# A four-layer graph network on one core: the node sweep written out for all 98 groups, the edge passes reordered

### What is the reference?

```python
h = relu(layernorm(x)); x = x + L0(h)   # edge attention: q[src], k[dst], softmax over all edges,
                                        # sum of v[dst]*attn by src, then Wo, bo
h = relu(layernorm(x)); x = x + L1(h)   # e = mlp([h[src], h[dst]]); agg = segment_sum(e, dst)
                                        # h + mlp([h, agg])
h = relu(layernorm(x)); x = x + L2(h)   # softmax weights per dst, weighted sum of h[src], unit norm,
                                        # added to h, two products, layer norm with gamma, beta
h = relu(layernorm(x)); x = x + L3(h)   # mean of h[src] by dst; [h, mean] @ W_out.T + b_out
```

### What does the change do?

The hardware loop is gone: every engine's slots are written out for all groups. In `p0` the normalization and the transposes move to an earlier slot, and two steps of the maxima table are shifted. The buffers `y` are gone: ACT writes each group's sums into the group's own rows of `rows_val` or `rows_dst`. `l2` and `l3` issue 9 and 10 groups of gathers ahead of the first scatter in place of 6 and 7, and spread the rest one by one over the same 19 and 18 gaps; for `l1` the rule gives the order of before. The sweep's buffers leave out the edge rows of the last 5 groups (`LATE`), so its first loads wait for 20 of the 25 scatter groups of `l3`; loads of `sum_mean` and the adding DMAs of POOL still wait for all.

```diff
-        def slots(engine, slot, last, first=1):
+        def slots(slot, last):
...
-            for s in range(first * R):
-                slot(straight(s), Group(s, s % R, s // 4, s // R))
-            with engine.Fori(first, TURNS) as i:
-                for j in range(R):
-                    def g(lag, j=j):
-                        return Group(i * R + (j - lag), (j - lag) % R, i * (R // 4) + (j - lag) // 4,
-                                     i + (j - lag) // R)
-                    slot(g, g(0))
-            for s in range(TURNS * R, last + 1):
+            for s in range(last + 1):
                 slot(straight(s), Group(s, s % R, s // 4, s // R))
...
+        LATE = 5
+        cap = (CH - U * LATE) * C
...
-            hold(*l3.due("scat", 64 * G))
+            hold(*l3.due("scat", 64 * (G - LATE)))
...
+                    if n.number == 0:
+                        hold(*l3.due("scat", 64 * G))
...
-            for ph, zero, rows_in, target, width, lead in ((l1, s_zero[1], gather1, S1, C, 4),
-                                                           (l2, s_zero[2], gather2, S2, AW, 6),
-                                                           (l3, s_zero[3], gather3, S3, C, 7)):
...
+            for ph, zero, one_in, per, target, sums, width, first, gaps in (
+                    (l1, s_zero[1], gather1, 2 * U, S1, RD, C, 4, 21), (l2, s_zero[2], gather2, U, S2, RV, AW, 9, 19),
+                    (l3, s_zero[3], gather3, U, S3, RD, C, 10, 18)):
+                done = 0
+                for g in range(-1, G):
+                    if g >= 0:
...
+                        scatter(ph, g, target, sums, width)
+                    goal = min(per * G, per * first + per * (G - first) * (g + 1) // gaps)
+                    for k in range(done, goal):
+                        one_in(k)
+                    done = goal
...
-            def put_y(ph, g, b):
+            def put_y(ph, g, sums, b):
                 act.wait_ge(*ph.due("y", g + 1))
-                if g >= 2:
-                    act.wait_ge(*ph.due("scat", 64 * (g - 1)))
-                cp(y[g % 2][:, :, 0:C], bank(b)).then_inc(ph["ysb"], 1)
+                cp(rows_at(sums, g), bank(b)).then_inc(ph["ysb"], 1)
... p0 on ACT
                 if b is not None:
-                    act.wait_ge(*p0.due("rs", b + 1))
-                    norm_relu(wA, rows_at(RS, b), mv, 0)
                     act.wait_ge(*p0.due("oh", b + 1))
                     act.activation(oh16, oh, ACT.Copy, scale=ABSENT).then_inc(p0["oh16s"], 1)
...
+                if a is not None:
+                    if a > 0:
+                        act.wait_ge(*p0.due("xT", a))
+                    act.wait_ge(*p0.due("rs", a + 1))
+                    norm_relu(wA, rows_at(RS, a), mv, 0)
... p0 on PE
                 kvq(0)
                 kvq(1)
+                if b is not None:
+                    pe.wait_ge(*p0.due("xn", b + 1))
+                    transposes(0, wA)
+                    transposes(1, wB, p0["xT"])
                 tab(0)
                 kvq(2)
                 tab(1)
                 kvq(3)
-                if b is not None:
-                    pe.wait_ge(*p0.due("xn", b + 1))
-                    transposes(0, wA)
-                    transposes(1, wB, p0["xT"])
                 tab(2)
                 tab(3)
...
-            v.wait_ge(*l3.due("scat", 64 * G))
+            v.wait_ge(*l3.due("scat", 64 * (G - LATE)))
```

More of the change, by code:

```diff
@@ L151, in build_gnn @@
         rr = sb("rr", [P, U])
-        ar_y, ar_far = 0, U * P
-        ar_sc = 2 * U * AW
+        ar_oh, ar_far = 0, U * P
+        ar_sc = ar_far + TF // 2
         ar_tab = ar_sc + CH * H
@@ L176, in cut @@
             return t if len(shape) == 1 else t.rearrange("p (a b) -> p a b", b=shape[1])
-        y = [cut(ar_y + k * U * AW, U, AW) for k in range(2)]
-        oh = cut(ar_y, U, P)
+        oh = cut(ar_oh, U, P)
         far_row = cut(ar_far, TF, dt=bf16)[0:1, :]
@@ L323, in build_gnn @@
         R = 8
-        TURNS = NG // R
-        assert TURNS > 2
         D_COUNTS = dict(s2=8, x1=8, s3=8, h1=2, xn4=2, h2=2, hT1=2, hT2=2, hT4=2, u1=2, u2=2,
                         o=4, s1=4, squares=1)
-        rows = [t[:, :, :].rearrange("p c f -> p (c f)")[:, 0:CH * C] for t in (RS, RD, RV)]
-        cap = CH * C
+        LATE = 5
+        cap = (CH - U * LATE) * C
+        rows = [t[:, :, :].rearrange("p c f -> p (c f)")[:, 0:cap] for t in (RS, RD, RV)]
         spot = 0
@@ L337, in place @@
                 w *= n
-            if cap < 24 * U * C:
+            if cap < 16 * U * C:
                 t = sb(f"d_{name}", [P, *shape])
@@ L372, in from_number @@
             def from_number(self, least):
-                return not isinstance(self.number, int) or self.number >= least
+                return self.number >= least
         def B(name, n):
             return bufs[name][n.residue % D_COUNTS[name]]
-        def slots(engine, slot, last, first=1):
+        def slots(slot, last):
             def straight(s):
@@ L472, in _ @@
                         fill(k, g)
-            hold(*l3.due("scat", 64 * G))
+            hold(*l3.due("scat", 64 * (G - LATE)))
             def base_of(n):
-                return bases[n.number] if isinstance(n.number, int) else n.number * ROWS
+                return bases[n.number]
             def fetch(n):
@@ L495, in keep @@
                     hold(d_out[n.residue % 4], n.quarter * 16)
-                if isinstance(n.number, int) and n.number == NG - 1:
+                if n.number == NG - 1:
                     for k in range(4):
@@ L511, in _ @@
             SL = LC + 2
-            slots(sp, sp_slot, NG - 1 + SL, 2)
+            slots(sp_slot, NG - 1 + SL)
             for k in range(4):
@@ L560, in _, with scatter @@
             pool.partition_all_reduce(hall[:, :], hsum[:, :], P, bass.bass_isa.ReduceOp.add).then_inc(sm["allsum"], 1)
-            def scatter(ph, g, table_ap, width):
+            def scatter(ph, g, table_ap, sums, width):
                 hold(*ph.due("ysb", g + 1))
@@ L567, in scatter @@
                 for u in range(U):
-                    pool.indirect_dma_start(out=table_ap, out_offset=at(col_of(idxO, g, u)), in_=y[g % 2][:, u, 0:width],
+                    pool.indirect_dma_start(out=table_ap, out_offset=at(col_of(idxO, g, u)), in_=sums[:, U * g + u, 0:width],
                                             in_offset=None, compute_op=ALU.add).then_inc(ph["scat"], 16)
@@ L573, in _ @@
                 hold(*l0.due("oidx", g + 1))
-                scatter(l0, g, S0, C)
+                scatter(l0, g, S0, RV, C)
             hold(*l0.due("scat", 64 * G))
-            def gather1(g):
-                if g >= 2:
[L579 to L594, removed]
-            for ph, zero, rows_in, target, width, lead in ((l1, s_zero[1], gather1, S1, C, 4),
-                                                           (l2, s_zero[2], gather2, S2, AW, 6),
-                                                           (l3, s_zero[3], gather3, S3, C, 7)):
[L599 to L607, removed]
+            def gather_one(ph, name, g, u, buf, width, table_ap, idx):
+                if u == 0 and g >= 2:
+                    hold(*landed(ph, name, g - 2))
+                pool.indirect_dma_start(out=buf[:, u, 0:width], out_offset=None, in_=table_ap,
+                                        in_offset=at(col_of(idx, g, u))).then_inc(ph[name, g % 4], 16)
@@ new lines, in gather1, with gather2, gather3 @@
+            def gather1(k):
+                g, u = k // (2 * U), k % (2 * U)
+                if u < U:
+                    gather_one(l1, "gs", g, u, rows_at(RV, g), C, S0, srcI)
+                else:
+                    if u == U and g >= 3:
+                        hold(*l1.due("took", g - 2))
+                    gather_one(l1, "gd", g, u - U, gB[g % 3], C, S0, dstI)
+            def gather2(k):
+                gather_one(l2, "gs", k // U, k % U, rows_at(RD, k // U), C, S1, srcI)
+            def gather3(k):
+                gather_one(l3, "gs", k // U, k % U, rows_at(RV, k // U, AW), AW, S2, srcI)
@@ new lines, in _ @@
+            for ph, zero, one_in, per, target, sums, width, first, gaps in (
[4 more added lines that the diff above has]
+                    if g >= 0:
+                        if ph is l1:
+                            hold(*l1.due("oidx", g + 1))
+                        scatter(ph, g, target, sums, width)
[3 more added lines that the diff above has]
+                    done = goal
+                    if g < 0:
+                        hold(zero, 16 * FILLS)
+                assert done == per * G
@@ L624, in _ @@
             PO = LF + 2
-            slots(pool, pool_slot, NG - 1 + PO, 2)
+            slots(pool_slot, NG - 1 + PO)
         @block.scalar
@@ L648, in act_p0, with scaled @@
                 a, b, d = at(0), at(1), at(2)
-                def scaled(u):
-                    act.wait_ge(*p0.due("f1", U * b + u + 1))
```

(81 more changed lines are left out.)

### What did one profiled run look like?

How to read it: one execution, slowest core, us unless ns; L and a number is a source line. 1 busy time by engine, 2 the same in 40 slices (tenths; PEclk the granted TensorE clock), 3 DMA queues, 4 the chain that set the end, 5 groups by cost and what they waited for, 6 DMA issues and landing times.

```text
span 2896.6 us, 39787 instructions
## 1 busy us (share of the span) xinstructions
PE 2218.2 (77%) x9950; PEld 1406.5 (49%) x9950; DVE 2019.9 (70%) x8151; ACT 1543.6 (53%) x4384; POOL 1415.2 (49%) x1209
## 2 busy tenths in 40 slices
PE   3888876552777776555537888399999999999997
PEld 2444433221444444454534444166666666666664
DVE  6888864441666664444426766289999999999996
ACT  2655531111444443222214544289898888888995
POOL 6775005666787887777866887411111111111110
PEclk9888878885998888677768989699999999999997
DMA  6565415535899734567332333457777777777772
GB/s 188 178 179 164 125 52 119 118 58 78 150 147 144 119 57 89 143 158 171 52 39 46 54 52 50 100 156 190 190 180 178 179 187 182 185 181 181 179 188 59
DMA packets 410600, 379.75 MB, mean 131 GB/s; under 512 B 34630, under 2 KB 309817, under 8 KB 410425
## 3 DMA queue, kind: packets, MB, share of 16 engines
q1 hardware_dynamic: 305401, 260.74, 32.1%
q0 software_dynamic: 105024, 117.20, 26.6%
HBM read 195.77 MB, written 182.04 MB: 130 GB/s over the span
## 4 chain that ended last, share of the span: by engine, by line
PE 39%; POOL 21%; issue 13%; DVE 12%; DMA 9%; ACT 5%; POOLq 0%; DVEq 0%; SPq 0%; ACTq 0%
PE pb L1001 7%; PE pb L1031 4%; POOL sum_weighted L568 4%; PE pb L1047 4%; PE pb L853 4%; DMA sum_attention<-area,idxO 3%; POOL sum_mean L568 3%; POOL sum_attention L568 3%; POOL rows_val L538 3%; PE pb L842 3%; POOL rows_dst L538 3%; POOL sum_edge_mlp L568 3%; PE pb L1072 3%; PE pb L1074 2%; PE pb L901 2%
## 5 line engine op out<-in xcount | busy, mean ns | idle before, releaser
L795 ACT ACTIVATE rows_dst<-rows_src,rows_val 128x128 f32<-128x128 f32 x1176 | 472.6, 487 | 1.6 <-DVE rows_val L1496 1.6
L616 POOL DMA_DIRECT2D rows_src<-sum_attention x98 | 84.9, 866 | 536.4 <-DMA rows_src<-in_x 517.6
L633 ACT ACTIVATE area<-pb 128x512 f32<-128x512 f32 (+1 forms) x175 | 88.2, 533 | 407.3 <-DMA sum_attention<-area,idxO 215.3
L621 POOL DMA_DIRECT2D out_x<-rows_dst x98 | 85.6, 874 | 326.8 <-DVE rows_dst L1506 313.1
L1425 DVE BATCH_NORM_STATS2 rows_val<-rows_src 128x6 f32<-128x128 f32 x1176 | 236.5, 277 | 11.0 <-DMA rows_src<-sum_attention 10.8
L1031 PE MATMUL pb<-ident,rows_dst 128*128 128x128 f32 x1176 | 183.8, 280 | 67.3 <-ACT rows_dst L795 44.9
L1001 PE MATMUL pb<-w,rows_dst 128*128 128x256 f32 x784 | 223.6, 408 | 0.0
L568 POOL DMA_INDIRECT sum_attention<-area,idxO x100 | 158.7, 1587 | 121.3 <-DMA sum_attention<-area,idxO 77.9
L636 ACT ACTIVATE sd<-mv,eps 128x4 f32<-128x4 f32 (+1 forms) x125 | 37.0, 296 | 305.7 <-DVE mv L1095 305.7
L845 PE MATMUL pb<-bias_parts,ones 3*128 3x512 bf16 x246 | 99.3, 404 | 123.6 <-ACT hTA L630 114.5
L568 POOL DMA_INDIRECT sum_mean<-area,idxO x100 | 160.2, 1602 | 58.4 <-issue 27.7
(11 more groups left out here) (235 smaller groups left out, 6283.0 us busy)
## 6 DMA issues: line engine op xcount, KB each, us to landing
sum_weighted<-zeros SPq DMA_DIRECT2D x18, 1430.0 KB
rows_src<-sum_weighted SPq DMA_DIRECT2D x98, 260.0 KB, 4.1
sum_attention<-bo_b SPq DMA_DIRECT2D x18, 1408.0 KB
sum_edge_mlp<-zeros SPq DMA_DIRECT2D x18, 1408.0 KB, 7.3
sum_mean<-zeros SPq DMA_DIRECT2D x18, 1408.0 KB, 7.5
rows_src<-in_x SPq DMA_DIRECT2D x98, 256.0 KB, 3.5
rows_dst<-sum_edge_mlp SPq DMA_DIRECT2D x98, 256.0 KB, 3.5
rows_src<-sum_attention POOLq DMA_DIRECT2D x98, 256.0 KB, 4.0
```

The source lines that it names most:

```text
L633: return act.activation(o, i, ACT.Copy)
L795: ins = act.activation(o[:, u, :], i[:, u, :], func, scale=m[:, 2, t:t + 1], bias=m[:, 3, t:t + 1])
```

### What were the times without the change?

| stretch (us) | stage | PE busy of 50 us | DVE | ACT | POOL | granted PE clock |
|---|---|---|---|---|---|---|
| 200 to 250 | `p0` | 44.53 | 41.02 | 30.05 | 37.80 | 0.80 |
| 300 to 350 | `p0` | 43.28 | 40.70 | 29.42 | 0.00 | 0.80 |
| 550 to 600 | `l0` | 29.07 | 21.97 | 5.43 | 31.29 | 0.83 |
| 850 to 900 | `l1` | 39.41 | 34.03 | 21.98 | 39.74 | 0.90 |
| 1250 to 1300 | `l2` | 29.53 | 23.32 | 12.73 | 39.21 | 0.80 |
| 1650 to 1700 | `l3` | 39.36 | 34.91 | 22.64 | 40.38 | 0.90 |
| 1950 to 2000 | sweep, written out | 50.00 | 48.44 | 46.26 | 9.40 | 1.00 |
| 2150 to 2200 | sweep, loop | 47.92 | 45.06 | 43.33 | 7.82 | 0.97 |
| 2750 to 2800 | sweep, loop | 49.91 | 48.40 | 46.25 | 9.37 | 1.00 |

### What did the forecast say?

It took PE to bound the sweep, POOL 700 to 1860 us, and in `p0` saw PE waiting for ACT with DVE close behind. 2894.6 - 18 - 30 - 12 - 7 = 2828, rounded to 2830 us, range 2795 to 2866.

### Did it help?

The kernel now needs 3.0% less time.

The kernel after takes 2807.3 us (median of four runs, 2801.28 to 2809.02), the kernel before 2895.05 us beside it (four runs, 2882.31 to 2902.16). The ratio is 0.9698, with a 95% interval of 0.9661 to 0.9735: 87.7 us less by the medians. The profiled execution took 2806.08 us, its span is 2804.3 us.

What follows compares the result with a forecast made beforehand.

Steps and rivals of the forecast that it cites:

- the first pass: In `p0`, PE's 41.6 us wait for ACT's one-hot copy, three quarters removed by the new order: -30 us.
- the sweep: From about 1900 us, writing out the loop removes nine jumps where DVE idles 17.3 us in all: -18 us.
- a rising clock: In `p0`, PE running without gaps and its granted clock rising from 0.8 would give more; no size given.
- the strongest way to a slower kernel: In the sweep, fetching written-out code stalls 1.5 us in each of 80 groups, costing 120 us: 2950 us; slower, chance 0.04.
- POOL's stretch: From 700 to 1860 us POOL bounds, nearly 40 of 50 us busy; only the head of `l3` gains: -12 us.
- Filling that with gathers: At the head of `l3`, 12 more gathers fill the 15.3 us that the first scatters wait for ACT: -12 us.
- free sum buffers: ACT's long waits for free `y` buffers go, but ACT is off the path there: 0.
- The start of the sweep: Loads are in early, but POOL's adding DMA, for which DVE waits 10.8 us, still follows the last scatter: -7 us.

### Why the direction was right and two of the terms were too small

**The outcome.** The kernel fell from 2895.05 to 2807.3 us. The forecast was 2830 us with a range of 2795 to 2866 us; it summed 67 us, and the profiles show 92.3 us. Two terms make the difference: the first pass (30 us forecast, 52.6 us measured) and the sweep (18 us forecast, 31.6 us measured).

**The main cause, in the first pass, is TensorE's clock.** In the first pass over the edges TensorE waited 41.6 us, once a slot, for ScalarE's copy of the one-hots. The forecast took this wait as what the new order would remove, and counted three quarters. That step failed. TensorE still waits 41.5 us, in two parts a slot with none above 1.0 us, and in 300 us it is busy for 257.48 us where it was busy for 263.16. What went is the half clock behind the long wait. In the kernel before, 15 of 21 waits of 1.4 to 2.6 us were followed by a stretch at 1.2 GHz, in which a pair of matmuls took 1.53 us in place of 0.83, the mean granted clock was 0.82, and VectorE waited 41.3 us of 300 for these matmuls. After the change the clock is 1.00, VectorE waits 3.2 us for them, and with 286.14 of 300 us busy it bounds the pass. The run that shows it leaves the order as it was: eight matmuls more per slot, over all 128 rows, in TensorE's idle stretch brought the clock to 1.00, the first scatter from 432.6 to 385.8 us and the kernel to 2859.93 us beside 2896.18 us (ratio 0.9883, 0.9864 to 0.9903). Eight matmuls of a single row in the same place filled the idle stretch as well but left the clock at 0.85, and brought nothing: first scatter at 424.6 us, 2889.26 us beside 2887.64 us. With the new order alone the first scatter came at 383.2 us, with all changes at 380.0 us. The forecast named a rising clock as a reason for more, without giving it a size. The Trainium skill states on the page "TensorE: Matmul & The Clock Gate", Part 1, that the throttled level is the default and activity releases it; the clock of 0.50 behind most of the long waits, and of 1.00 with the gap filled by full-row matmuls, agree. In the kernel whose gap was filled by one-row matmuls it stayed at 0.85.

**The size of this term varies between profiles.** Kernels that kept the old order and its clock of 0.82 to 0.86 had their first scatter at 421.4 to 432.6 us, so against the 380.0 us of the kernel after the term is 41 to 53 us; the profile of before is at the upper end.

**The sweep: the right place, a turn too cheap.** The forecast read nine idle stretches of VectorE, 17.3 us, as the whole cost of the hardware loop in the node sweep. The nine jumps cost 31.6 us, 3.5 us each on average. TensorE idles about 2 us behind VectorE. Behind three jumps its clock stayed at 1.00, and the four steps from the jump on took 2.3 to 2.5 us more than four in the middle of a turn. Behind six it fell to 0.50, and they took 3.5 to 4.0 us more. With the sweep alone written out its 97 steps took 931.3 us in place of 964.9. With VectorE's part alone written out they took 934.1 us, so it was VectorE's jump. The forecast named as the strongest way to a slower kernel that written-out code would be fetched too slowly. It did not happen: TensorE is busy 800.00 of 800 us.

**The two gains were not independent.** With the new order of the first pass alone, the loop of the same code cost more, 982.8 us for the steps, so that kernel took 2863.7 us and showed less than its first pass had gained. Each of its nine jumps had three instruction packets in place of two, a second stall of VectorE (9.5 us in all) and the half clock behind it. Writing the loop out removed that too: alone the two parts took 35.6 and 23.9 us off, and the whole change 87.7 us. Of the 28.2 us between, 17.9 us (982.8 - 964.9) are what the loop cost more beside the new order. The forecast added its terms as if they were independent. With 24 more semaphore increments ahead of VectorE's loop the steps took 968.0 us without a second stall, so what makes the third packet stays open.

**POOL's stretch: one term about right, one left out.** In the last edge pass, `l3`, POOL waited 15.3 us for ScalarE at its head. Filling that with gathers was put at 12 us, and `l3` fell by 10.3 us. Elsewhere the forecast was zero. The same rule in the pass before it, `l2`, where no such wait stood at the head, cost 4.9 us, while POOL's waits for its own landings grew from 15.4 to 24.2 us; fewer gathers lie between the scatters there. The scatters of the attention pass `l0` took 4.3 us more. The forecast put free sum buffers at nothing, since scatters wait for landings, and `l0` and `l1` show no gain. No run tried these parts by themselves, so their numbers are read from the two traces and their causes are argued.

**The start of the sweep: about right.** The earlier loads were put at 7 us, since POOL's adding DMA still comes after the last scatter. From the last scatter to the sweep's first addition it was 6.1 us; no run tried it by itself.

### What carries over to other kernels?

A wait on TensorE costs what it lasts and, where the granted clock falls behind it, the half-speed stretch that follows: look at the clock in steps of 2 us around a wait before summing it, and prefer several short gaps to a long one (here two a slot of at most 1.0 us left the clock at 1.00, and one of 1.4 to 2.6 us did not). If the order can't be changed, full-row matmuls in the gap may pay: here 192 useless ones made the kernel 36.3 us faster. A hardware loop on an engine of a full pipeline should be charged at the lengthening of the steps around its jump, here 2.3 to 4.0 us for an idle stretch of 1.8 to 2.3 us, not at the idle time of one engine.

### What did the runs show of the hardware that was not expected?

- Matmuls of one row (1x396) in the gap left the granted clock at 0.85, and it fell to 0.50 even in slots without any idle time; as many matmuls of 128 rows (128x384) with about the same length (1.46 against 1.51 us for eight) kept it at 1.00. TensorE's busy time in the gap shows no difference between the two.
- Only VectorE's jump cost the pipeline time that stands out of the spread: 934.1 us with VectorE alone written out, 931.3 us with all engines. With it alone written out the packets of one instruction queue fell from 128 to 107.
- The same loop cost 964.9, 962.5, 963.5 and 968.0 us in four kernels and 982.8 us in a fifth, where VectorE stalled a second time 9 times, for 9.5 us, a few instructions behind the jump. That kernel has 137 packets in this queue in place of 128, one more at each of the nine jumps, so the packet counts around a jump are worth a look when a stall waits for nothing that the profile shows.
